# Unread products in TensorE's gaps: start, second local attention, router chains

## The chip, the cores and the metric

The kernel runs on all 8 cores of one Trainium2 chip; each core works on 16 of the 128 batches (512 tokens of width 128), and the cores exchange nothing. The metric is the time of one execution on the device, in microseconds, which is that of the slowest core. A core has TensorE (PE, matrix products), VectorE (DVE), ScalarE (ACT), GpSimd (POOL) and SyncE (SP, which issues the transfers). Each takes its instructions in their written order and waits on semaphores.

## The reference

Two transformer blocks, each with an attention and a mixture of experts, every part with a residual:

```python
x = x + _L0_attn_ref(_L0_cond_ref(x, cond_512, ...), ...)      # adapter, then softmax attention, 16 heads of 64
x = x + _L0_ffn_ref(_L0_cond2_ref(x, cond_512, ...), ...)      # modulated linear, then 8 experts top 2 + a shared one
x = x + _L1_attn_ref(_L1_cond_ref(x, cond_512, ...), ...)      # local attention over heads, then a recurrent attention
x = x + _L1_ffn_ref(_L1_cond2_ref(x, cond_512, ...), ...)      # generated linear, RMS norm, 8 experts top 2
```

The adapter projects down with weights that the condition scales, applies relu and projects up. `_L1_cond_ref` is two modulated linears around an attention among the 16 heads of each token. `_L1_attn_ref` keeps, for each head, a decayed sum of outer products of keys with keys and with values, and solves an 8x8 system with it at every token. Everything is float32.

## The kernel before

All sizes are per core. `attention_phase` does the first block's attention over four tiles of 128 tokens. It is a pipeline of turns t=-2 to 4: the adapter (A) and the norm for turn t+2, queries and keys (Bq) for tile t+1, scores (Cs) for tile t, output (Do) for tile t-1. Turn -2 has TensorE run the condition's gates, then down, fold, up, the sums with the residual (`a_pe` "down fold up sum xnT"), the transposition `normalized(0)` and `queries(0)`; between them it waits for VectorE and ScalarE. All weights and inputs come over one transfer queue; the tiles of x for the residual are issued last.

`mixing_phase` does the rest, in two chunks of 256 tokens (c=0, 1). Four mixtures of experts (chunk 0 and 1 of the first block, then of the second) are cut in units: `unit_up` makes two products of 128x256, L913 and L914, ScalarE applies silu, VectorE multiplies (`unit_mul`, L1652), `unit_down` (L929) makes four products of 128 columns (two by two), ScalarE scales and GpSimd adds. The functions `then` of each engine write out by hand how many units come between which steps. No planner is involved; the order in `then` is the order on the engine.

Names by step: `k_x2T`, `k_kx`, `k_scores` (L1038), `k_mix` (L1047) and `k_y` (L1054) are the local attention; `m_project` (L1060, L947), `m_gate_rank`, `m_forgets`, `m_states` (L1109) and `m_summed` (L1123, the sum over the solved systems) are TensorE's part of the recurrent attention. VectorE makes the eight-step elimination of the systems (`m_elimination(c)`, lines 1932 to 1968) and the substitution, written between the steps of the other chunk. `s_ogT` (L952), `s_x3T` (L1148, L1150), `s_t` (L1157, L1161), `s_z` (L947, L1167), `s_znT` (L952) and `s_r1` (L1177) are the router chain: output projection, generated linear, norm, transposition, router product; VectorE's `s_squares` is L2062. A chunk's router chain must be through before its last mixture starts.

L1300 is ScalarE's helper for all its operations, L1719 VectorE's product with a per-batch factor, L947 a helper for products by tile. In the chunk-1 part nothing stands between TensorE's steps:

```python
            k_x2T(1)
            k_kx(1)
            k_scores(1, 0)
            k_scores(1, 1)
            k_mix(1, 0, 0)
            k_mix(1, 0, 1)
            k_mix(1, 1, 0)
            k_mix(1, 1, 1)
            k_y(1)
            m_project(1)
```

## Time and profile before

| | us |
|---|---|
| median of 3 runs (lowest to highest) | 325.13 (325.01 to 325.3) |
| the profiled execution | 325.76 |
| its span on the slowest core, core 3 | 323.8 |
| spans of cores 0, 1, 2 | 322.8, 320.8, 320.4 |
| spans of cores 4, 5, 6, 7 | 322.5, 321.2, 321.5, 322.0 |

The span goes from a core's first instruction to its last; the time of an execution has some 2 us more around it. The profile is one execution, shown for its slowest core if no other is named. Busy time is summed by engine; a TensorE instruction is one pass, and a float32 product has two, so that 16 products read x32. A pass's length includes its way through the array, which overlaps the next pass. The granted clock (PEclk) is TensorE's, 1.00 for 2.4 GHz and 0.50 for 1.2; in a stretch it is a mean over the two levels. In a timeline the square brackets give how long the engine had been idle before the row, and who released it. Idle time of an engine that is not waited for costs nothing.

### The profile page before, as it was taken

The page shows a single profiled execution, that of the slowest core. Times are in us where ns is not written, and L with a number is a line of the kernel's source. Part 1 is how long each engine was busy: PE and PEld are TensorE (multiplying, and loading weights), DVE is VectorE, ACT ScalarE, POOL GpSimd, SP SyncE. Part 2 cuts the span into 40 slices and gives each one's busy share as a digit, 9 for nine tenths or more (in the row PEclk, how much of TensorE's full clock was granted, in tenths as well). Part 3 has the DMA queues.
Part 4 walks back from the last instruction along what each step waited for, and adds up shares of the span by engine and source line. Part 5 has one row for each costly group of instructions (what it writes and reads, how often), then busy time and mean ns, then how long its engine had stood idle before and what let it go on. Part 6 is the DMA issues. An engine that isn't in the chain of part 4 may idle for free.

```text
span 323.8 us, 5575 instructions; the slowest of 8 cores (320.4 to 323.8 us)
## 1 busy us (share of the span) xinstructions
PE 264.8 (82%) x1711; PEld 211.9 (65%) x1711; DVE 198.0 (61%) x428; ACT 125.8 (39%) x268; POOL 55.3 (17%) x70
## 2 busy tenths in 40 slices
PE   1659779898899999989999471978997699788994
PEld 1324546756688878789689362952995477667894
DVE  0117779796783527682890499768875998443431
ACT  1001433345754647723484212033333335034753
POOL 4012432314021140010501000020000003012123
PEclk9999989799999999999999776765799589799999
DMA  7998950000000002100000000000000000000000
GB/s 180 287 341 254 230 185 10 8 2 4 3 0 2 0 0 45 20 2 0 2 1 1 0 2 0 0 0 3 0 0 0 3 0 2 2 0 0 18 1 16
DMA packets 7672, 13.15 MB, mean 41 GB/s; under 512 B 4071, under 2 KB 6413, under 8 KB 6877
## 3 DMA queue, kind: packets, MB, share of 16 engines
q1 hardware_dynamic: 7645, 12.82, 13.8%
q8 instruction: 14, 0.23, 0.3%
q14 instruction: 13, 0.11, 0.1%
HBM read 12.31 MB, written 0.51 MB: 40 GB/s over the span
## 4 chain that ended last, share of the span: by engine, by line
PE 46%; DVE 18%; issue 11%; SPq 9%; ACT 7%; DMA 5%; POOL 1%; DVEq 1%; ACTq 0%; POOLq 0%
PE ps L1109 9%; SPq L2475 7%; PE ps L929 5%; PE ps L1047 5%; DMA shared<-x 5%; PE ps L913 5%; PE ps L914 4%; PE ps L1038 3%; PE ps L1123 3%; PE ps L947 3%; DVE shared L511 2%; ACT shared L1300 2%; PE ps L318 2%; ACT L1300 2%; DVE p_hid L1652 1%
## 5 line engine op out<-in xcount | busy, mean ns | idle before, releaser
L1652 DVE TENSOR_TENSOR p_hid<-p_sil,ps 128x256 f32<-128x256 f32 x68 | 27.6, 416 | 23.1 <-ACT p_sil L1300 23.1
L1300 ACT ACTIVATE p_sil<-ps 128x256 f32<-128x256 f32 x68 | 25.5, 385 | 32.3 <-PE ps L914 29.0
L1109 PE MATMUL ps<-shared,w_w 128*128 128x128 f32 x128 | 28.7, 396 | 0.7 <-ACT w_w L1300 0.7
L1109 PEld LDWEIGHTS ps<-shared,w_w 128*128 128x128 f32 x128 | 26.2, 219 | 3.6 <-issue 2.3
L230 PE MATMUL ps<-shared 128*128 128x512 f32 x48 | 25.6, 666 | 1.0 <-ACT shared L358 0.8
L929 PEld LDWEIGHTS ps<-w_w,p_hid 128*128 128x128 f32 x144 | 20.8, 191 | 6.1 <-issue 4.7
L1047 PE MATMUL ps<-w_ident,shared 128*128 128x128 f32 x128 | 17.6, 307 | 8.8 <-DVE shared L1835 8.8
L929 PE MATMUL ps<-w_w,p_hid 128*128 128x128 f32 x144 | 22.1, 278 | 2.4 <-DVE p_hid L1652 2.3
L1047 PEld LDWEIGHTS ps<-w_ident,shared 128*128 128x128 f32 x128 | 17.2, 222 | 9.2 <-issue 9.2
L1300 ACT ACTIVATE p_scaled<-ps,p_cw 128x128 f32<-128x128 f32 x68 | 21.0, 369 | 5.2 <-DVE p_cw L2096 2.9
L1300 ACT ACTIVATE shared<-ps 128x256 f32<-128x256 f32 (+4 forms) x28 | 12.4, 479 | 25.8 <-PE ps L947 9.4
L929 PEld LDWEIGHTS ps<-w_w_dn,p_hid 128*128 128x128 f32 x128 | 18.4, 192 | 5.7 <-issue 4.5
L913 PE MATMUL ps<-p_yT,w_w 128*128 128x256 f32 x72 | 22.0, 387 | 0.0
L914 PE MATMUL ps<-p_yT,w_w 128*128 128x256 f32 x72 | 21.4, 379 | 0.0
L929 PE MATMUL ps<-w_w_dn,p_hid 128*128 128x128 f32 x128 | 19.6, 280 | 1.9 <-DVE p_hid L1652 1.6
L913 PE MATMUL ps<-p_xnT,w_w_up 128*128 128x256 f32 x64 | 20.9, 411 | 0.0
L1584 POOL TENSOR_TENSOR p_res<-p_res,p_scaled 128x256 f32<-128x256 f32 x16 | 11.7, 730 | 51.8 <-ACT p_scaled L1300 51.6
L914 PE MATMUL ps<-p_xnT,w_w_up 128*128 128x256 f32 x64 | 20.4, 403 | 0.0
L1300 ACT ACT_TABLE_LOAD x13 | 16.7, 1283 | 5.4 <-DVE shared L1818 2.7
L1584 POOL TENSOR_TENSOR p_acc<-p_acc,p_scaled 128x256 f32<-128x256 f32 x16 | 12.0, 753 | 38.9 <-ACT p_scaled L1300 38.6
L230 PEld LDWEIGHTS ps<-shared 128*128 128x128 f32 x48 | 9.2, 210 | 10.7 <-issue 10.4
L914 PEld LDWEIGHTS ps<-p_yT,w_w 128*128 128x128 f32 x72 | 13.7, 190 | 1.8
(234 smaller groups left out, 487.2 us busy)
## 6 DMA issues: line engine op xcount, KB each, us to landing
w_w<-w SPq DMA_DIRECT2D x1, 2304.0 KB
w_w_up<-w_up SPq DMA_DIRECT2D x1, 2048.0 KB
shared<-w_qkv SPq DMA_DIRECT2D x1, 1536.0 KB, 9.2
late<-early_rows SPq DMA_DIRECT2D x1, 1183.0 KB, 13.5
w_w<-w SPq DMA_DIRECT2D x1, 1152.0 KB
w_w_dn<-w_dn SPq DMA_DIRECT2D x1, 1024.0 KB
shared<-w_out SPq DMA_DIRECT2D x1, 512.0 KB, 11.8
shared<-start SPq DMA_DIRECT2D x1, 353.0 KB, 3.2
```

Source lines behind the costliest of these rows:

```text
L230: last = nc.tensor.matmul(bank[:, j * 512:(j + 1) * 512], xnT[:, tile, :], w_qkv[:, part * INNER + j * 512:part * INNER + (j + 1) * 512], ...
L913: nc.tensor.matmul(bank[:, 0:CH], wa, x_in, start=True, stop=True)
L914: nc.tensor.matmul(bank[:, CH:2 * CH], wb, x_in, start=True, stop=True).then_inc(up, 1)
L929: last = nc.tensor.matmul(tile_(DOWN_BANKS[u // 2 % 2], n), tile_(hid[:, u % RING, :], n), weights, start=(which == 0 and n == 0), stop=(w ...
L947: last = nc.tensor.matmul(tile_(bank, n), tile_(lhsT, n), rhs, start=True, stop=True)
L1038: last = nc.tensor.matmul(bank, ident[:], prod[:, at:at + size], start=(d == 0), stop=(d == D1 - 1))
L1047: last = nc.tensor.matmul(tile_(M_BANK[0], n), prod[:, (n * H1 + o) * D:(n * H1 + o + 1) * D], ident[:], start=(o == 0), stop=(o == H1 - 1))
L1109: last = nc.tensor.matmul(state[:, h, :], blocks[:, n, first + h].rearrange("p b n -> p (b n)"), U_[:, n, :, first + h], start=True, stop= ...
L1300: return nc.scalar.activation(out_, in_, func, **kw)
L1584: tt(total, before, scaled[:, at % 2, :], ALU.add).then_inc(acc, 1)
L1652: tt(hid[:, u % RING, :], sil[:, u % RING, :], UP_BANK[u % RING][:, CH:2 * CH], ALU.mult).then_inc(mul, 1)
L2475: sp.dma_start(tile[:], dram[name]).then_inc(loaded, 16)
```

## The change

Two helpers named `keep_clock` issue products of 128x128 weights with 256 moving columns into a PSUM bank that is free at that place and that nobody reads before it is overwritten. In the first phase they read 256 columns of the tile `rot`, which VectorE sets to 1.0 first, with a semaphore `ones`; in the second the identity and the first expert's weights. There are 64: 17 in turn -2 and before it, 30 in chunk 1's local attention, 17 in the router chains and behind chunk 1's sums. All other instructions and waits stay as they are, in the same order.

```diff
+        def keep_clock(count):
+            for _ in range(count):
+                nc.tensor.matmul(psZ[:, 0:AT], rot[:, 0, 0:P], rot[:, 0, 0:AT], start=True, stop=True)
+        pe.wait_ge(ones, 1)
+        keep_clock(5)
         pe.wait_ge(loaded, LOADS)
...
     def vector(dve, mixing):
+        nc.vector.memset(rot[:, 0, 0:AT], 1.0).then_inc(ones, 1)
...
+        def keep_clock(bank, count):
+            for _ in range(count):
+                nc.tensor.matmul(ps[:, bank, 0:CH], ident[:], w13[:, 0, 0, :], start=True, stop=True)
...
             m_summed(1)
+            keep_clock(6, 2)
             units.to(49)
...
             s_z(1)
+            keep_clock(6, 2)
             units.to(52)
             units.flush(2)
             s_znT(1)
```

The other places show in TensorE's order. The start of turn -2, from the gates to the first transposition; before, `L220` and `L222` are the gates, `L273` down, `L282` fold, `L308` up, `L339` and `L340` the sums:

```order
L220 MATMUL ps<-shared 64x16
L222 MATMUL ps<-shared 128x16 x2
L273 MATMUL ps<-shared 64x256
L282 MATMUL ps<-shared 32x256
L308 MATMUL ps<-shared 128x256 x2
L339 MATMUL ps<-shared 128x128
L340 MATMUL ps<-shared 128x128
```

and now, where `L222` is the added product, `L228` and `L230` the gates, `L282` down, `L293` fold, `L321` up:

```order
L222 MATMUL ps<-shared 128x256 x5
L228 MATMUL ps<-shared 64x16
L230 MATMUL ps<-shared 128x16 x2
L222 MATMUL ps<-shared 128x256 x2
L282 MATMUL ps<-shared 64x256
L222 MATMUL ps<-shared 128x256
L293 MATMUL ps<-shared 32x256
L222 MATMUL ps<-shared 128x256
L321 MATMUL ps<-shared 128x256 x2
L222 MATMUL ps<-shared 128x256 x2
L354 MATMUL ps<-shared 128x128
L355 MATMUL ps<-shared 128x128
```

Five added products stand ahead of the gates, two behind them, and one or two behind each step.

TensorE in chunk 1's local attention, from the transposition on (`L952`), before:

```order
L952 MATMUL ps<-w_ident,p_acc 128x128 x2
L947 MATMUL ps<-w_kwT,shared 128x128 x2
L1038 MATMUL ps<-shared,w_ident 128x144 x16
L1047 MATMUL ps<-w_ident,shared 128x128 x32
L1054 MATMUL ps<-shared,w_owT 128x256
L1060 MATMUL ps<-w_wfb,shared 128x32 x2
```

and now, from behind the keys' product, with `L971` the added product, `L1061` the scores, `L1070` the mix, `L1077` the output product:

```order
L971 MATMUL ps<-w_w,w_ident 128x256 x6
L1061 MATMUL ps<-shared,w_ident 128x144 x16
L971 MATMUL ps<-w_w,w_ident 128x256 x14
L1070 MATMUL ps<-w_ident,shared 128x128 x8
L971 MATMUL ps<-w_w,w_ident 128x256
L1070 MATMUL ps<-w_ident,shared 128x128 x8
L971 MATMUL ps<-w_w,w_ident 128x256
L1070 MATMUL ps<-w_ident,shared 128x128 x8
L971 MATMUL ps<-w_w,w_ident 128x256
L1070 MATMUL ps<-w_ident,shared 128x128 x8
L971 MATMUL ps<-w_w,w_ident 128x256 x3
L1077 MATMUL ps<-shared,w_owT 128x256
```

The 32 products of the mix are cut in four with one added product between each two, 14 stand ahead of them and 3 behind; 3 more follow the output product.

TensorE in the router chain of chunk 0, before, from the last states (`L1109`) to `s_z`:

```order
L1109 MATMUL ps<-shared,w_w 128x128 x16
L952 MATMUL ps<-w_ident,shared 128x128 x2
L1148 MATMUL ps<-shared,w_wo 128x256
L1150 MATMUL ps<-w_wo,shared 128x128 x2
L1157 MATMUL ps<-p_x3T,p_Uw 30x32 x8
L1161 MATMUL ps<-p_acc,w_ident 128x128 x2
L947 MATMUL ps<-w_vmat,shared 128x128 x2
L1167 MATMUL ps<-w_vmat,shared 128x128 x2
```

and now, from the last states (`L1132`) on, with `L971` the added product:

```order
L1132 MATMUL ps<-shared,w_w 128x128 x16
L971 MATMUL ps<-w_w,w_ident 128x256 x2
L975 MATMUL ps<-w_ident,shared 128x128 x2
L971 MATMUL ps<-w_w,w_ident 128x256 x2
L1171 MATMUL ps<-shared,w_wo 128x256
L1173 MATMUL ps<-w_wo,shared 128x128 x2
L971 MATMUL ps<-w_w,w_ident 128x256 x2
L1180 MATMUL ps<-p_x3T,p_Uw 30x32 x8
L1184 MATMUL ps<-p_acc,w_ident 128x128 x2
L971 MATMUL ps<-w_w,w_ident 128x256 x2
L965 MATMUL ps<-w_vmat,shared 128x128 x2
L1190 MATMUL ps<-w_vmat,shared 128x128 x2
```

Two added products stand ahead of each of the four steps; four more follow `s_z`, and one the transposition after it.

## Rows read from the trace of the kernel before

**Rows 1.** The page: two engines' busy time, and the granted clock in 40 slices.

```profile
PE 264.8 (82%) x1711; PEld 211.9 (65%) x1711; DVE 198.0 (61%) x428; ACT 125.8 (39%) x268; POOL 55.3 (17%) x70
...
PEclk9999989799999999999999776765799589799999
```

**Rows 2.** Core 3 by stretch: length, busy us (instructions) by engine, PEclk, DMA.

```profile
core 3: us, PE busy (x) PEld busy (x) DVE busy (x) ACT busy (x) POOL busy (x), PEclk, DMA share, GB/s
200.75:211.60 10.85, 10.18 (x64) 10.01 (x65) 8.24 (x14) 0.00 (x0) 0.00 (x0) 0.73 0.00 0
211.60:217.03 5.43, 4.15 (x18) 3.76 (x18) 3.33 (x11) 1.63 (x5) 0.64 (x1) 0.67 0.00 0
244.64:250.28 5.64, 3.90 (x37) 3.10 (x35) 3.73 (x6) 2.48 (x6) 0.00 (x0) 1.00 0.00 0
250.28:276.95 26.67, 20.14 (x95) 16.26 (x95) 24.34 (x69) 9.53 (x26) 3.70 (x5) 0.81 0.01 2
```

**Rows 3.** Timeline of core 3, start: start, length (us), engine, line [idle <-releaser].

```profile
21.84 3.75 PE L230 MATMUL ps<-shared 128*128 128x512 f32 x4 [0.81 <-ACT shared L358]
...
28.63 1.99 PE L230 MATMUL ps<-shared 128*128 128x512 f32 x4
...
47.31 0.46 POOL L434 TENSOR_TENSOR shared<-shared 128x128 f32<-128x128 f32 x1 [1.42 <-DMA shared<-x]
```

**Rows 4.** Core 0, the loads of x: issue first and last, and landing.

```profile
L212 SPq DMA_DIRECT2D shared<-x x4: 328/380/1641, 31.3 to 62.9; - x4
...
DMA to landing us min/median/max: 1.8/8.3/15.1
```

**Rows 5.** Timeline of core 0 at the same place.

```profile
47.30 0.59 POOL L434 TENSOR_TENSOR shared<-shared 128x128 f32<-128x128 f32 x1
```

**Rows 6.** Chain of waits of core 3, last mixture: start, length (us), what.

```profile
298.38 0.43 PE ps L913 x2
```

**Rows 7.** Timeline of core 3, local attention of chunk 1.

```profile
182.37 0.88 PE L947 MATMUL ps<-w_kwT,shared 128*128 128x128 f32 x4 [0.82 <-DVE shared L1719]
...
186.42 5.68 PE L1038 MATMUL ps<-shared,w_ident 128*128 128x144 f32 x32 [3.18 <-DVE shared L1801]
...
193.11 1.01 DVE L1814 TENSOR_REDUCE shared<-shared 128x32 f32<-128x512 f32 x1 [0.17 <-ACT shared L1300]
...
200.75 10.18 PE L1047 MATMUL ps<-w_ident,shared 128*128 128x128 f32 x64 [8.64 <-DVE shared L1835]
...
211.03 0.42 DVE L1719 TENSOR_TENSOR shared<-ps,p_style 128x256 f32<-128x256 f32 x1 [2.23 <-PE ps L1047]
...
211.60 0.67 PE L1054 MATMUL ps<-shared,w_owT 128*128 128x256 f32 x2 [0.68 <-DVE shared L1719]
```

**Rows 8.** Timeline of core 0, the row reductions of chunk 1.

```profile
194.39 1.01 DVE L1814 TENSOR_REDUCE shared<-shared 128x32 f32<-128x512 f32 x1 [1.11 <-ACT shared L1300]
```

**Rows 9.** Timeline of core 1, the mix of chunk 1.

```profile
199.91 8.91 PE L1047 MATMUL ps<-w_ident,shared 128*128 128x128 f32 x64 [8.65 <-DVE shared L1835]
```

**Rows 10.** Timeline of core 3, router chain of chunk 0.

```profile
246.47 0.67 PE L1148 MATMUL ps<-shared,w_wo 128*128 128x256 f32 x2 [1.43 <-ACT shared L1300]
...
247.77 0.64 PE L1157 MATMUL ps<-p_x3T,p_Uw 128*30 128x32 f32 x16 [0.18 <-ACT p_x3T L1300]
...
249.02 0.68 PE L947 MATMUL ps<-w_vmat,shared 30*128 30x128 f32 x4
...
250.28 0.42 DVE L2062 TENSOR_REDUCE p_ms<-shared 128x2 f32<-128x256 f32 x1
```

**Rows 11.** Timeline of core 3, the sums of chunk 0 and of chunk 1.

```profile
234.15 3.69 PE L1123 MATMUL ps<-late,w_ident 128*128 128x256 f32 x16
...
276.95 5.38 PE L1123 MATMUL ps<-shared,w_ident 128*128 128x256 f32 x16 [2.05 <-DVE shared L2023]
```

**Rows 12.** Timeline of core 3, router chain of chunk 1.

```profile
284.03 0.41 DVE L1652 TENSOR_TENSOR p_hid<-p_sil,ps 128x256 f32<-128x256 f32 x1
...
294.28 1.62 PE L929 MATMUL ps<-w_w_dn,p_hid 128*128 128x128 f32 x12 [0.34 <-DVE p_hid L1652]
```

More of the change, by code:

```diff
@@ L157, in attention_phase @@
     ZEROED = 4
+    ones = sem("ones")
     s_pe = Steps(sem("setup_pe"), "gates")
@@ L223, in tensor @@
         last.then_inc(s_pe("gates"), 1)
+        keep_clock(2)
         pe.wait_ge(*s_act.done("ugb"))
@@ L274, in turn @@
                                  stop=True).then_inc(a_pe("down"), 1)
+                if t == -2:
+                    keep_clock(1)
             if Bq:
@@ L282, in turn @@
                 nc.tensor.matmul(psA[0:AH, AT:2 * AT], fold[:], gated[:], start=True, stop=True).then_inc(a_pe("fold"), 1)
+                if t == -2:
+                    keep_clock(1)
             mixing(t, "v")
@@ L310, in turn @@
                 last.then_inc(a_pe("up"), 1)
+                if t == -2:
+                    keep_clock(2)
             mixing(t, "y")
@@ L342, in turn @@
             if t == -2:
+                keep_clock(5)
                 normalized(0)
+                keep_clock(1)
                 queries(0)
@@ L1246, in then @@
             k_x2T(1)
+            keep_clock(2, 1)
             k_kx(1)
+            keep_clock(2, 6)
             k_scores(1, 0)
             k_scores(1, 1)
+            keep_clock(2, 14)
             k_mix(1, 0, 0)
+            keep_clock(2, 1)
             k_mix(1, 0, 1)
+            keep_clock(2, 1)
             k_mix(1, 1, 0)
+            keep_clock(2, 1)
             k_mix(1, 1, 1)
+            keep_clock(2, 3)
             k_y(1)
+            keep_clock(2, 3)
             m_project(1)
@@ L1265, in then @@
             m_states(1, 3)
+            keep_clock(7, 2)
             s_ogT(0)
+            keep_clock(7, 2)
             s_x3T(0)
+            keep_clock(7, 2)
             s_t(0)
+            keep_clock(7, 2)
             s_z(0)
+            keep_clock(6, 4)
             s_znT(0)
+            keep_clock(6, 1)
             s_r1(0)
```

## The prediction

> **What bounds the kernel now.** I read the page first, then the busy time by stretch, then the timeline of core 3 (the slowest) and the same places on the other cores; in each I ask who waits for whom. The busy shares [rows 1] say little by themselves: TensorE 82%, VectorE 61%. The line of the granted clock says more: it is down in the slices from 180 to 235 us and around 255 us, the places that the change fills. So the question is whether TensorE's speed decides the end there, and whether an extra product has room.
>
> Four stretches have different bounds.
>
> Start, 0 to 47 us. Four passes of 512 columns take 3.75 us at 21.84 us and 1.99 us at 28.63 [rows 3], so TensorE runs at half speed until about 25 us (the recorded clock begins later and shows 1.00). But GpSimd's x+b_out at 47.31 waited 1.42 us for the x transfer: on core 3 a faster start gains nothing. On core 0 the transfer lands 15.1 us after its issue at 31.3, at 46.4 [rows 4], and the same add starts at 47.30 [rows 5]: at most 0.8 us is to be had.
>
> Local attention of chunk 1, 181 to 217 us. VectorE interleaves it with chunk 0's elimination. TensorE is idle before the scores for 3.18 us, and before the mix for 8.64 [rows 7]. At full clock VectorE would be nearly the bound: its row reductions (L1814) waited 0.17 us on core 3 [rows 7], 1.11 on core 0 [rows 8]; its L1719 behind the mix waited 2.23 us for TensorE [rows 7].
>
> From 217 to 244.6 us and from 250.28 to 276.95 us VectorE is the bound: in the second stretch it is busy 24.34 of 26.67 us [rows 2], the rest being the short steps between dependent operations. TensorE's cold products of 251 to 261 us lie behind it and cost nothing. At both ends of that stretch the work goes hand to hand: router chain 0 (244.64 to 250.28 [rows 2]) ends in VectorE's L2062, which starts as soon as ScalarE's square is there and has the second elimination queued behind it; router chain 1 (282 to 297 us) releases the last mixture, which TensorE then streams to the end.
>
> **The change part by part.** Price of one added product (128 weight columns, 256 moving columns, two passes in fp32): the same shape of L913 takes 0.43 us of TensorE's time in a full stream [rows 6]; at half clock 0.86. There are 64: 17 in the start, 30 in chunk 1's attention, 17 in the router chains; 27.5 us at full clock. One adds nothing only if it ends before the next real operand is there. It adds no wait to another engine but the start's, where VectorE sets a tile to ones first, within the 5 us in which nothing else can run.
>
> Start (5+2+1+1+2+5+1). At full clock they fit; at half clock the five between sum and normalization take 4.3 us in a gap of about 3.2, a loss of 1.1. The best case is the transfer's bound: 0 on core 3, 0.8 on core 0. I take -0.2, ends -0.8 and +1.1.
>
> Chunk 1, up to the row reductions. The keys' product (L947, 0.88 us [rows 7]) takes half at full clock: 0.44 us, all of it passed on; then VectorE is the bound, with 0.17 us more. So -0.6 on core 3, and up to -1.5 on core 0 with its 1.11 us of waiting [rows 8]. The 6 products before the scores take 2.6 us of 3.18: hidden; at half clock 5.2, 2 us late.
>
> Chunk 1, the mix. 64 passes of 128 columns, at a quarter of 0.43 us each, are 6.85 us; the three products between its parts add 1.29, and the three after it another 1.29, while the way over VectorE's L1719 to the output product (L1054) takes 0.8 us from the last pass (0.57 of them from L1719's start [rows 7]). From the mix's start to L1054 that is 9.4 to 9.6 us, with the clock full. Before it is 211.60-200.75=10.85 on core 3 [rows 7], whose clock was down for more than half of it (mean 0.73 [rows 2]); on core 1 the mix takes 8.91 us [rows 9], so 9.6 to L1054. So the added products eat what the clock gives on a usual core, and 1.3 us are left on core 3.
> And the clock will not be full there. The 14 products (6.0 us) start when the scores end: those start 0.44 us earlier than 186.42 [rows 7] and take 3.9 us at full clock (32 passes of 144 columns), so they end at 189.9 and the 14 near 195.9, and the mix can start at 200.75-0.6=200.15. That leaves TensorE idle for over 4 us. Rows 11 show what a shorter hole does: after 2.05 us of idleness the sums of chunk 1 took 5.38 us in place of the 3.69 of chunk 0's, because the clock fell while they ran. A cold 3 us in the mix cost 1.5 us more. Usual core: -0.7+1.5=+0.8. Core 3: -0.6, then 9.5+1.5 (or +3, if as long as now) against 10.85, so +0.15 to +1.6, then the projections after it at full clock -1.3 (12 passes of 128 columns, each 0.107 us less, out of 5.43 us to the norms [rows 2]): -1.7 to -0.3. The time is that of the slowest of eight; another core takes core 3's place. I take 0, ends -3.2 (clock full throughout: -0.6-1.3-1.3) and +1.8. Behind it VectorE is the bound again and passes the shift on one for one.
>
> Router chain 0 (2,2,2,2,4,1). The first pair is hidden, because ScalarE first keeps the last states. From ogT's issue at 244.64 (0 here): pair to 0.86, ogT to 1.07, second pair to 1.93 against x3T's start at 1.83 [rows 10]: 0.1 late. x3T and two base products, 0.86: 2.79; pair: 3.65, against L1157 at 3.13: 0.52 late. L1157 and L1161 (0.64 us [rows 10] less its drain, and 0.43; 1.0): 4.65; pair: 5.51, against L947 at 4.38 [rows 10]: 1.13 late, and L2062 with it, less a tenth of slack. So +1.0 on the path at full clock, +2.7 at half. The 4 and the 1 are hidden behind the norm and the copy. In exchange the first products of mixture 2 run at full clock, which gains 0, since VectorE is the bound there.
>
> Chunk 1's sums (L1123): TensorE's idle 2.05 us before them stay as they are: 0; -1.7 if the clock should hold.
>
> Router chain 1 (2 after the sums, 2 after the base). The first pair puts unit 48's products 0.86 us later; its activation had hardly any slack, and VectorE's product for it (284.03 [rows 12]) is queued in front of the norm steps: +0.55. The second pair delays unit 51, whose second product is the last thing that the twelve passes of L929 (294.28 [rows 12]) wait for, and the transposition for the router stands behind these: +0.85. Both at a clock that is full already (1.00 in that part of the page's line), so nothing comes back.
>
> Sum: -0.2+0+1.0+0+0.55+0.85=+2.2. On the profiled execution: span 323.8+2.2=326.0, its time 325.76+2.2=328.0. The three runs lie 0.6 lower (325.13); since core 3 was 1.0 us behind the next core in that profile and loses least, I take 0.3 off: **327.0 us**.
>
> **A rule that speaks for the change, and one against.** The trace says that gaps cost clock [rows 11]. "TensorE: Matmul & The Clock Gate" of the Trainium skill, under "Why this matters for your kernels", tells one to leave no idle holes between bursts; filled gaps would then keep 2.4 GHz, which is the first rival. The same page of the Trainium skill (Part 1) has a peak-current limit that takes a die to 13/16 of the clock once three of its cores run dense products. By it the sum would be 6 us more (rival 4); the recorded levels of this trace are 0.5 and 1 alone, with eight cores busy, so it disagrees so far.
>
> **Rivals.**
> 1. The clock holds everywhere on the filled stretches, L1123 included. Core 3: -0.2-3.2-1.7+2.4=-2.7, so 325.13-2.7=322.4 us. Core 0 comes to nearly the same (its reductions -1.5, mix -0.1, sums -1.7, start -0.8, plus 2.4: 322.8-1.7=321.1 span). For it: the filled gaps are long ones. Against it: over 4 us still empty before the mix, and L1123's gap unfilled. Chance 0.14.
> 2. It holds in the mix but not at L1123: core 3's span 323.8-1.0, core 0's 322.8+0.0 to +0.2, so 323.0, 0.8 less than now: 324.3 us, within 324.0 to 325.7. For it and against it: the same as for rival 1. Chance 0.19, half of it faster and half the same.
> 3. The added products themselves run at half clock on the slowest core, in router chain 0 (+1.7 more) and in chunk 1 (up to +1.8). It decides where the clock is already down when ogT or the scores come, so that filling lengthens the gap it fills. 327.0+1.7 to 3.5, about 330. For it: the clock does fall around here in the page's line [rows 1]; against it: an engine kept busy gets it back. Chance 0.12.
> 4. Denser work on all cores brings a lower level (by the limit above). The TensorE-bound end would show it most: the last 25 us, from 298.38 [rows 6] on. With the level of that page of the Trainium skill that is an estimate of 25/0.81-25=6 us, so 333 us. No row speaks for it. Chance 0.03.
>
> Forecast: 0.52, by itself 325.9 to 328.3.
>
> **How the numbers follow.** About 0.2% (0.65 us) is what a measurement of this kernel tells from no change. Faster: rival 1 and half of rival 2, 0.23. Same: the other half and the forecast's edge, 0.13. Slower: the rest of the forecast and rivals 3 and 4, 0.64. The range 323.8 to 329.4 leaves out most of rival 1, half of rival 3 and rival 4.
>
> **What would show it.** GpSimd's x+b_out starts at 47.3 on core 3 as now; L1814's counterpart no longer waits for ScalarE; clock down at some moment of the mix on most cores; 9.5 to 11.5 us from mix to output product; L2062's counterpart 6.6 us (5.64 now) behind ogT's old place, with about 1 us of VectorE idle before it; about 1.4 us more from the end of chunk 1's sums to the last mixture's first product. If the x transfer lands earlier, or the clock is full in every mix, or L2062's counterpart does not wait, the forecast is wrong.

## The result, and the profile of the changed kernel

The changed kernel takes 329.95 us (median of four runs, 328.76 to 330.5) against 325.22 (four runs, 325.01 to 325.33): ratio 1.0141, 95% interval 1.0113 to 1.017. The forecast was 327.0, its range ended at 329.4. Executions that a whole die at a lower clock disturbed, or that lie over 1.5% above the fastest of their kernel, are left out of all times here and below.

The page of the profiled execution (330.05 us) is that of core 0, with a span of 326.6 us. Busy time, and the granted clock in 40 slices (as in [rows 1]):

```profile
PE 282.4 (86%) x1839; PEld 229.6 (70%) x1839; DVE 198.6 (61%) x429; ACT 125.5 (38%) x268; POOL 55.5 (17%) x70
...
PEclk9999998799999999999999997995999898978999
```

TensorE is 17.6 us busier, and the clock is fuller (the two lines are of different cores, 3 and 0): of the low slices from 180 to 235 us those at 196 to 204 and at 220 to 229 us are left, and about 255 us an 8 stands in place of the 5. The time went up all the same. The spans of four of the cores (in the profile of before 322.8, 320.8, 320.4 and 323.8):

```profile
core 0: 326.6 us, clock 0.953
core 1: 323.2 us, clock 0.968
core 2: 324.2 us, clock 0.963
core 3: 324.3 us, clock 0.968
```

To find the place I set the same steps of both traces side by side on all eight cores. Each row is the time from one start to the next, median of eight cores:

| stretch (lines of before) | before | changed |
|---|---|---|
| gates L220 to queries(0) L230 | 16.67 | 13.27 |
| to GpSimd's x+b_out L434 | 24.25 | 24.67 |
| to the first unit L913 | 36.35 | 36.67 |
| to the product ahead of chunk 0's elimination, L1926 | 97.45 | 97.78 |
| to chunk 1's row reductions L1814 | 12.69 | 11.54 |
| to the mix L1047 | 7.64 | 7.68 |
| to the output product L1054 | 9.66 | 11.45 |
| to the sums of chunk 0, L1123 | 21.72 | 21.35 |
| through router chain 0 to L2062 | 16.13 | 17.79 |
| to L2030, behind the sums of chunk 1 | 32.21 | 31.96 |
| through router chain 1 to its L1177 | 14.32 | 16.06 |
| to the end of GpSimd's last add | 24.77 | 24.77 |

Medians of stretches do not add up to the change of the mean span, which is +2.4 us (321.9 to 324.2). Means over the cores do: -2.0 up to the elimination, -1.1 from there to the mix, +2.0 from the mix to the output product, -0.2 from there to the sums of chunk 0, +1.2 through router chain 0, +0.35 to behind the sums of chunk 1, +2.1 through router chain 1 (1.74 on seven cores, 4.9 on core 0).

**Start.** Core 3, timeline (start, length, what, idle before and releaser); the counterparts of before are in [rows 3]:

```profile
1.61 4.61 PE L222 MATMUL ps<-shared 128*128 128x256 f32 x10 [1.61 <-DVE shared L462]
...
6.14 0.39 PE L228 MATMUL ps<-shared 64*64 64x16 f32 x2
...
16.07 2.32 PE L222 MATMUL ps<-shared 128*128 128x256 f32 x10
...
20.58 1.96 PE L239 MATMUL ps<-shared 128*128 128x512 f32 x4 [0.37 <-ACT shared L375]
...
44.94 0.46 POOL L451 TENSOR_TENSOR shared<-shared 128x128 f32<-128x128 f32 x1 [2.21 <-DMA shared<-x]
```

The queries' passes take 1.96 us in place of 3.75: the clock is up at 10.9 us, where half clock lasted until about 25. The gates pay for it, since they wait until the five added products end (6.14 us), where they started at 5.16 on this core before (in the mean of the cores 5.68 before, 6.06 now). GpSimd's add again waits for the x transfer, longer than before (2.21 us in place of 1.42), and now it does so on all eight cores, where before core 3 was the only one. The transfer itself lands 2.4 us earlier on this core in this profile.

**Chunk 1's attention.** Core 3, the same view; before in [rows 7]:

```profile
180.67 0.68 PE L965 MATMUL ps<-w_kwT,shared 128*128 128x128 f32 x4 [0.35 <-DVE shared L1758]
...
184.53 4.16 PE L1061 MATMUL ps<-shared,w_ident 128*128 128x144 f32 x32 [0.59 <-DVE shared L1840]
...
188.52 6.21 PE L971 MATMUL ps<-w_w,w_ident 128*128 128x256 f32 x28
...
198.64 3.65 PE L1070 MATMUL ps<-w_ident,shared 128*128 128x128 f32 x16 [3.92 <-DVE shared L1874]
...
202.57 1.95 PE L1070 MATMUL ps<-w_ident,shared 128*128 128x128 f32 x16
...
208.79 1.46 PE L971 MATMUL ps<-w_w,w_ident 128*128 128x256 f32 x6
...
210.09 0.59 PE L1077 MATMUL ps<-shared,w_owT 128*128 128x256 f32 x2
```

The keys' product (L965) and the scores run at full clock. TensorE then stands idle for 3.92 us before the mix, and the mix's first quarter takes 3.65 us where each of the others takes 1.95: the clock fell. By stretch, with the same core's start of the sums' wait (columns as in [rows 2]):

```profile
core 3: us, PE busy (x) PEld busy (x) DVE busy (x) ACT busy (x) POOL busy (x), PEclk, DMA share, GB/s
198.64:210.09 11.45, 11.45 (x77) 11.14 (x78) 8.53 (x15) 0.00 (x0) 0.00 (x0) 0.85 0.01 1
242.55:249.88 7.33, 7.33 (x54) 5.87 (x53) 3.73 (x7) 2.59 (x6) 0.00 (x0) 1.00 0.00 0
249.88:277.37 27.49, 20.52 (x104) 16.49 (x104) 24.59 (x69) 9.39 (x26) 3.60 (x5) 0.94 0.01 1
```

The mix has a granted clock of 0.85 in place of 0.73 and still takes 11.45 us in place of 10.85 on this core, 9.54 to 9.70 on the seven others.

**Router chain 0.** Core 3, before in [rows 10]:

```profile
243.65 1.03 PE L971 MATMUL ps<-w_w,w_ident 128*128 128x256 f32 x4
...
244.58 0.67 PE L1171 MATMUL ps<-shared,w_wo 128*128 128x256 f32 x2
...
245.53 1.03 PE L971 MATMUL ps<-w_w,w_ident 128*128 128x256 f32 x4
...
246.49 0.55 PEld L1180 LDWEIGHTS ps<-p_x3T,p_Uw 128*30 128x30 f32 x16 [0.33 <-issue]
...
247.63 1.03 PE L971 MATMUL ps<-w_w,w_ident 128*128 128x256 f32 x4
...
248.59 0.52 PEld L965 LDWEIGHTS ps<-w_vmat,shared 30*128 30x128 f32 x4 [0.33 <-issue]
...
249.88 0.42 DVE L2101 TENSOR_REDUCE p_ms<-shared 128x2 f32<-128x256 f32 x1 [1.82 <-ACT shared L1339]
```

Each step stands behind a pair. From a pair's issue to the next step it takes 0.96 us (245.53 to 246.49), and L2101 (L2062 before) waits 1.82 us for ScalarE where it did not wait.

**Sums and router chain 1.** Core 3, before in [rows 11, 12]:

```profile
277.37 3.69 PE L1146 MATMUL ps<-shared,w_ident 128*128 128x256 f32 x16 [2.12 <-DVE shared L2062]
...
280.90 1.03 PE L971 MATMUL ps<-w_w,w_ident 128*128 128x256 f32 x4
...
283.50 0.42 DVE L1691 TENSOR_TENSOR p_hid<-p_sil,ps 128x256 f32<-128x256 f32 x1 [0.64 <-ACT p_sil L1339]
...
295.10 0.42 DVE L1691 TENSOR_TENSOR p_hid<-p_sil,ps 128x256 f32<-128x256 f32 x1 [1.04 <-ACT p_sil L1339]
```

The sums are at full clock on this core now (3.69 us, 5.38 before); on four of the eight they still take 5.38, before on five. The product of unit 48 waits 0.64 us and that of unit 51 1.04 us. Core 0 had more to bear, its chain 1:

```profile
286.90 0.41 PE L975 MATMUL ps<-w_ident,shared 128*128 128x128 f32 x2 [0.64 <-DVE shared L2095]
...
288.04 0.67 PE L1171 MATMUL ps<-shared,w_wo 128*128 128x256 f32 x2 [0.73 <-ACT shared L1339]
...
289.34 0.92 PE L1180 MATMUL ps<-p_x3T,p_Uw 128*30 128x32 f32 x16 [0.18 <-ACT p_x3T L1339]
...
290.19 1.22 PE L1184 MATMUL ps<-p_acc,w_ident 128*128 128x128 f32 x4
...
293.34 2.08 PE L971 MATMUL ps<-w_w,w_ident 128*128 128x256 f32 x4
...
295.21 1.06 PE L931 MATMUL ps<-p_xnT,w_w_up 128*128 128x256 f32 x2
```

At 289.34 us, right after TensorE had stood idle for 0.64, 0.73 and 0.18 us between short steps, the clock falls and stays at half for nearly 7 us; the added pair takes 2.08 us. The other cores have the same waits here without a fall, so these waits alone do not explain it. This core needs 19.20 us for the stretch that takes the others 16.06, and it is the slowest.

### The profile page after: what moved, and what is told of

The parts are those of the page before. It is cut to its first block, busy times and chain, and to the rows that moved or that the text cites. A ratio compares the mean times of both kernels' runs of the same rounds, so it can differ in the third digit from the quotient of the medians.

```text
span 326.6 us, 5833 instructions; the slowest of 8 cores (323.0 to 326.6 us)
## 1 busy us (share of the span) xinstructions
PE 282.4 (86%) x1839; PEld 229.6 (70%) x1839; DVE 198.6 (61%) x429; ACT 125.5 (38%) x268; POOL 55.5 (17%) x70
## 4 chain that ended last, share of the span: by engine, by line
PE 49%; DVE 17%; issue 12%; SPq 8%; ACT 7%; DMA 4%; DVEq 1%; POOL 0%; ACTq 0%; POOLq 0%
PE ps L1132 9%; SPq L2514 6%; PE ps L931 5%; PE ps L947 5%; PE ps L1070 5%; PE ps L932 5%; DMA shared<-x 4%; PE ps L971 3%; PE ps L1146 3%; PE ps L333 2%; PE ps L239 2%; ACT L1339 2%; DVE shared L529 1%; ACT p_sil L1339 1%; ACT shared L1339 1%
## 5 line engine op out<-in xcount | busy, mean ns | idle before, releaser
L1132 PE MATMUL ps<-shared,w_w 128*128 128x128 f32 x128 | 28.7, 396 | 5.1 <-ACT w_w L1339 5.1
L1132 PEld LDWEIGHTS ps<-shared,w_w 128*128 128x128 f32 x128 | 26.3, 226 | 7.1 <-issue 5.9
L947 PEld LDWEIGHTS ps<-w_w_dn,p_hid 128*128 128x128 f32 x128 | 19.1, 196 | 7.6 <-issue 6.2
L971 PE MATMUL ps<-w_w,w_ident 128*128 128x256 f32 x94 | 24.3, 396 | 0.0
L239 PE MATMUL ps<-shared 128*128 128x512 f32 x48 | 23.1, 610 | 0.6 <-ACT shared L375 0.4
L1339 ACT ACTIVATE shared<-ps 128x256 f32<-128x256 f32 (+4 forms) x28 | 12.3, 478 | 23.3 <-PE ps L965 7.8
L931 PE MATMUL ps<-p_xnT,w_w_up 128*128 128x256 f32 x64 | 20.6, 406 | 0.0
L1070 PE MATMUL ps<-w_ident,shared 128*128 128x128 f32 x128 | 16.7, 292 | 4.1 <-DVE shared L1874 4.1
L1070 PEld LDWEIGHTS ps<-w_ident,shared 128*128 128x128 f32 x128 | 16.3, 206 | 4.9 <-issue 4.6
L932 PE MATMUL ps<-p_xnT,w_w_up 128*128 128x256 f32 x64 | 19.6, 389 | 0.0
L971 PEld LDWEIGHTS ps<-w_w,w_ident 128*128 128x128 f32 x94 | 17.6, 199 | 2.2 <-issue 0.2
## 6 DMA issues: line engine op xcount, KB each, us to landing
late<-early_rows SPq DMA_DIRECT2D x1, 1183.0 KB, 11.5
```

The lines of the kernel that those rows point to most:

```text
L239: last = nc.tensor.matmul(bank[:, j * 512:(j + 1) * 512], xnT[:, tile, :], w_qkv[:, part * INNER + j * 512:part * INNER + (j + 1) * 512], ...
L931: nc.tensor.matmul(bank[:, 0:CH], wa, x_in, start=True, stop=True)
L932: nc.tensor.matmul(bank[:, CH:2 * CH], wb, x_in, start=True, stop=True).then_inc(up, 1)
L947: last = nc.tensor.matmul(tile_(DOWN_BANKS[u // 2 % 2], n), tile_(hid[:, u % RING, :], n), weights, start=(which == 0 and n == 0), stop=(w ...
L971: nc.tensor.matmul(ps[:, bank, 0:CH], ident[:], w13[:, 0, 0, :], start=True, stop=True)
L1070: last = nc.tensor.matmul(tile_(M_BANK[0], n), prod[:, (n * H1 + o) * D:(n * H1 + o + 1) * D], ident[:], start=(o == 0), stop=(o == H1 - 1))
```

## Experiments

Besides the time I give the **mean of the cores' spans** against that of the kernel before in the same call, over the kept runs of both. Its standard error is 0.15 to 0.3 us, and 0.4 for the changed kernel. It is sharper than the time (the spans of the kernel before scatter around it with a standard deviation of 0.9 to 1.7 us, and its median time by call from 325.3 to 327.8) and says more of the usual core; the ratio says what the slowest does. "Fall" is a stretch of TensorE's granted clock at 0.50.

### One part alone

Each keeps one group of added products of the change and drops the others, as here for router chain 1:

```diff
-            keep_clock(7, 2)
             s_ogT(0)
...
             m_summed(1)
             keep_clock(6, 2)
...
             s_z(1)
             keep_clock(6, 2)
```

> Only the 17 products of the start; chunk 1 and the router chains as before. Forecast's term: -0.2 us, because the x transfer was taken as fixed. Theory A (the parts add, each with the length that its stretch shows in the trace of the changed kernel): the queries come 3 us earlier, the first x add 2.3 us earlier, and 0.9 us of that is given back because the clock's fall near 54 to 61 us lasts 6.8 us in place of 3.4; with 0.3 more up to the diagonal of chunk 0 the total is -1.1 us, 324.1 us. Theory B (what the parts do depends on where the clock's falls come, so a shift by itself moves them): the early gain is the same, but the falls in the attention of chunk 1 and in router chain 0 land elsewhere and the slowest core's total lies anywhere from -2 to +1 us, with a wider spread of the runs than the 0.3 us of before.

> Only the 30 products of chunk 1's local attention. Forecast's term: 0 (-3.2 to +1.8). Theory A: the row reductions come 0.5 to 1.7 us earlier than before, from the mix to the output product it takes 1.8 us more with one 3.4 us period at half clock and 2.8 with two, so the norm steps of chunk 1 come 0.9 us later than before on a usual core, 1.5 on the worst; router chain 0 and the rest as before: +1.0 us, 326.2 us. Theory B: with the start unshifted the 14 products before the mix do not meet a fall, the mix runs at full clock, and the total is -0.7 to 0 us.

> Only the 13 products of router chain 0. Forecast's term: +1.0 us. Theory A: the squares' sum comes 1.67 us later behind chunk 0's sums on the cores whose clock was full in this chain before, 0.4 on those whose clock was down (their chain had cost 1.3 more before); VectorE loses another 0.6 near the middle of the second elimination, where its unit products wait for ScalarE: +2.0 us, 327.2 us. Theory B (the added products keep the clock in the following units and this repays it): +0.5 us or less.

> Only the two pairs behind chunk 1's sums and in router chain 1. Forecast's term: +1.4 us (0.55 and 0.85). Theory A: +1.7 us (0.86 and 0.87, each pair in full), 326.9 us, and the clock full throughout this stretch. Theory B: the clock falls inside router chain 1 on some core, as it did on one core of the changed kernel for 6.8 us and 3.2 us of time: +3 us or more on the slowest core.

| alone | ratio to before (95%) | mean of the spans |
|---|---|---|
| start | 1.0007 (0.9969 to 1.0045) | -0.5 |
| attention of chunk 1 | 1.0007 (0.9978 to 1.0035) | +0.35 |
| router chain 0 | 0.9977 (0.9948 to 1.0005) | -0.3 |
| chunk 1's sums and router chain 1 | 1.0086 (1.0052 to 1.0119) | +2.2 |

The start gains 3.4 us up to the queries and gives most of it back: x+b_out comes only 0.7 to 2.7 us earlier on seven cores and 0.4 later on one, the fall near 54 to 61 us is longer than before's (0.2 to 1.1 us), and the later falls move. That is half of theory A's -1.1 and within theory B's range. The attention alone takes 11.9 us from mix to output product, as theory A said; its total lies between theory A's +1.0 and theory B's 0. Router chain 0 takes 17.79 us in place of 16.13, as theory A said, and yet the total does not rise: theory A's +2.0 is refuted. The clock stays full on seven of eight cores from 230 us until the last mixture is nearly through, so that chunk 1's sums take 3.69 us on all eight cores, where five of them took 5.38 before; and three cores had a cold chain 0 before, which now costs them 0.4 us more and not 1.67. Core 0 of this kernel, timeline:

```profile
276.21 3.69 PE L1134 MATMUL ps<-shared,w_ident 128*128 128x256 f32 x16 [2.04 <-DVE shared L2040]
```

Router chain 1 alone is most of the loss. All eight cores take 1.74 us more in it; one of them falls to half clock there for 3 us more (theory B's case), and two show something else in the last mixture (at the end of this section).

### The whole, and without one part

> The changed kernel itself again, beside the next three on one chip. Theory A (the parts add): the mean over the cores' spans is the sum of what the four parts alone gave against before, -0.5+0.35-0.3+2.2=+1.8 us. Theory B (they interact): the four first profiles of it gave +2.3 us on that mean against the kernel before; if it stays there, half a microsecond or more belongs to no part alone.

> The changed kernel without the two pairs behind chunk 1's sums and in router chain 1. Theory A (each pair costs its own length, whatever stands before): 1.73 us less than the changed kernel beside it on every core, and 3 us less on the slowest, because no core falls to half clock in router chain 1. Theory B (the fall in that chain comes from the shift of the grid of falls by the other parts): a core at half clock there in the profile all the same, and only 1.7 us less.

> The changed kernel without the 13 products of router chain 0. Theory A (in the whole they do not keep the clock behind them, as one fall lies in chunk 1's sums anyway, so they cost their 1.7 us less what a chain at half clock costs): 0.5 to 1.5 us less than the changed kernel on the mean of the spans, +1.5 to +2.5 against before. Theory B (they repay as they did alone): as the changed kernel or above it, +2.8 or more against before.

> The 30 products of the attention and the 13 of router chain 0, nothing else. Alone they moved the mean of the cores' spans by +0.35 and -0.3 us. Theory A (they add): 0 us on that mean. Theory B (chain 0 pays for itself only where the clock then stays full until behind chunk 1's sums; the attention's products move the falls so that one lies in these sums again): the squares' sum 1.7 us later than with the attention alone on most cores, the sums of chunk 1 at half clock (1.7 us longer) on most, mean of the spans +1.5 to +2.5 us against before.

| kernel | ratio to before (95%) | mean of the spans |
|---|---|---|
| changed, again (four runs) | 1.0156 (1.0103 to 1.0209) | +3.3 |
| without router chain 1 | 1.0069 (1.0042 to 1.0095) | +1.8 |
| without router chain 0 | 1.0076 (1.0049 to 1.0103) | +1.7 |
| attention and router chain 0 only | 1.0089 (1.0069 to 1.011) | +2.6 |

The parts do not add. The clearest case is attention and router chain 0: +0.05 by addition, +2.6 together. Of the whole it is less sure: alone the parts sum to +1.8, together they give +3.3 here, but the four runs of the result have a mean span of 324.8 us, +2.3 against the 322.5 of the kernel before in the call of the parts. By the difference of two calls chain 0 costs 3.25-1.73=1.5 us in the whole (give or take 0.5), near its full length, while alone it paid for itself. The traces show a part of the reason, in the number of cores on which chunk 1's sums run at half clock (5.38 us): before 5 of 8; with the attention alone 0, with chain 0 alone 0, with both 3; without chain 0 0, without chain 1 7, changed 4 in one profile and 7 in the other (of an execution of 334.88 us, which is not among the four). What the attention's or chain 0's products give there by themselves (1.7 us on five cores) is to be had once, and chain 0's shift of 1.7 us behind the attention's products puts these sums back on a fall. Core 3 of the kernel with attention and chain 0, the same sums:

```profile
278.80 5.38 PE L1134 MATMUL ps<-shared,w_ident 128*128 128x256 f32 x16 [2.04 <-DVE shared L2048]
```

For the attention with chain 0 theory B holds in size (+2.6 where it gave at most +2.5), but its reason only in part: three cores and not most have cold sums. In its profile the mean span is +2.25 against before: +2.0 from mix to output product, +1.2 through chain 0, -0.8 to the row reductions and -0.2 in all the rest. In the stretch to behind the sums of chunk 1 it gets 0.1 us back, where each part alone got 1.05. For the kernel without chain 1 theory A holds on the usual core (-1.5 us), and the slowest gains 3 us (326.6 in place of 329.65, medians of the slowest spans), since no core falls there. Without chain 0 it is 1.5 less and +1.7 against before, as theory A said.

### What the attention's term is made of

The edit with 22 and none; the other two make one half of it each.

```diff
             k_scores(1, 1)
-            keep_clock(2, 14)
+            keep_clock(2, 22)
             k_mix(1, 0, 0)
-            keep_clock(2, 1)
             k_mix(1, 0, 1)
-            keep_clock(2, 1)
             k_mix(1, 1, 0)
-            keep_clock(2, 1)
             k_mix(1, 1, 1)
-            keep_clock(2, 3)
             k_y(1)
-            keep_clock(2, 3)
             m_project(1)
```

> Attention of chunk 1 alone, with 1, 6 and 22 products where 1, 6 and 14 stood, and none in or behind the mix. Theory A (the hole of over 4 us before the mix makes the clock fall inside it, and the six products in and behind the mix are pure cost): the clock is full in the mix, from mix to output product 7.7 to 8.2 us (before 9.6, with all thirty products 11.4 to 12.3), and the norm steps come 2.5 to 3 us earlier than before; total -1.5 to -2.5 us, as far as router chain 0 does not fall to half clock in turn. Theory B (VectorE or the mix's own waits hold it): 9.6 us or more from mix to output product, the total within 0.5 us of before less the 1.2 us that the scores gain.

> The attention alone with 1, 6 and 14 products and none in or behind the mix: the six are taken away, the hole of 4 us stays. Theory A (the hole makes the clock fall in the mix, and that is the larger part): a fall at the start of the mix on all cores, 9.9 to 10.3 us from mix to output product (8.5 with 22, 9.6 before), mean of the spans -0.5 to -1.3 us against before. Theory B (the six were the whole loss, a gap of 4 us does no harm): 8.5 us as with 22, and -2.5 us or more.

> The attention alone with 1, 6 and 22 products and the six in and behind the mix (and three behind the output product) as in the changed kernel: the hole is filled, the six stay. Theory A: the clock is full in the mix, 9.4 to 9.8 us from mix to output product (8.5 without the six, 11.4 with 14 and the six), mean of the spans -1 to -2 us. Theory B (the hole is not what costs): 11 us or more, and the mean above before.

| attention alone, with | mix to output product, us | ratio to before (95%) | mean of the spans |
|---|---|---|---|
| nothing (before) | 9.66 | | |
| 14 and the nine in and behind | 11.86 | 1.0007 (0.9978 to 1.0035) | +0.35 |
| 14, none | 9.69 | 0.9989 (0.9958 to 1.0021) | -1.2 |
| 22 and the nine | 9.81 | 0.9956 (0.9929 to 0.9983) | -1.6 |
| 22, none | 8.48 | 0.994 (0.9903 to 0.9977) | -2.8 |

One timeline row of each mix, core 0, with 14 and none, with 22 and none, and with 22 and the nine (its first and last quarter):

```profile
199.32 9.01 PE L1058 MATMUL ps<-w_ident,shared 128*128 128x128 f32 x64 [3.90 <-DVE shared L1849]
```

```profile
199.58 7.38 PE L1058 MATMUL ps<-w_ident,shared 128*128 128x128 f32 x64 [0.46 <-DVE shared L1849]
```

```profile
199.54 2.02 PE L1058 MATMUL ps<-w_ident,shared 128*128 128x128 f32 x16 [0.48 <-DVE shared L1854]
...
206.27 1.95 PE L1058 MATMUL ps<-w_ident,shared 128*128 128x128 f32 x16
...
208.06 1.46 PE L959 MATMUL ps<-w_w,w_ident 128*128 128x256 f32 x6
```

With the hole filled the idle time ahead of the mix is 0.5 us in place of 3.9 and all 64 passes run at full clock. The hole costs 1.2 us (9.69-8.48) without the products in and behind the mix and 2.05 (11.86-9.81) with them, since with them some cores fall twice (11.46 us with one fall, 12.3 to 12.4 with two). Those products cost 1.3 us (9.81-8.48) with the hole filled and 2.2 (11.86-9.69) with it open. Both causes stand; on the mean of the spans the hole is 1.6 to 1.95 us and the products 1.2 to 1.55, too close for theory A's "the larger part", while theory B (no harm by the hole) is refuted. The best of the four is faster than the kernel before.

### Only where TensorE waits anyway

```diff
             keep_clock(7, 2)
             s_ogT(0)
-            keep_clock(7, 2)
+            keep_clock(7, 1)
             s_x3T(0)
-            keep_clock(7, 2)
             s_t(0)
-            keep_clock(7, 2)
             s_z(0)
```

> Router chain 0 alone, with 2 and 1 products ahead of the transposition and of the output projection, none ahead of the generated linear and of the norm's product, 4 and 1 behind them (8 in place of 13). Theory A (the pairs ahead of these two steps only cost, and the rest is enough to keep the clock after the chain): the squares' sum comes 0.1 us later behind the sums of chunk 0 than before (1.7 with all), the clock is full from 246 us on and in the sums of chunk 1 (1.7 us won there): mean of the cores' spans -1.3 us or more. Theory B (only the full set keeps the clock): a fall in 245 to 280 us on most cores, mean within 0.5 us of before.

> The attention's 1, 6 and 22 and the 13 of router chain 0. With the attention filled alone the sums of chunk 1 already ran at full clock on seven of eight cores. Theory A (chain 0's products repay only by that clock): now they cost their 1.7 us in full, the mean of the spans is -1.1 us against before. Theory B (they repay by something else too, such as units at full clock): -2.5 us or more.

Cut to what hides, router chain 0 takes 16.29 us (0.16 more than before, near the 0.1 expected), but falls come at 257 to 267 us and again in the sums of chunk 1, on seven of eight cores: ratio 1.0029 (0.9996 to 1.0063), mean +0.8. Theory B's falls are there, and the mean is worse than its 0.5: the 1.7 us ahead of the steps are at once the price and what keeps the clock. Beside the filled mix the full chain 0 gives 1.0018 (0.9996 to 1.0041) and a mean of +0.1, where the filled mix alone gave -2.8: there the sums were at full clock on all eight cores without it, so it costs its 1.7 us and more than theory A's sum, with falls in the sums on three cores and in chain 1 on one of them. On these three and a fourth core of the same die the granted clock is 0.81 for 2.0 to 3.5 us just before, which may have a part in it; it was not tried.

### The best version, and the start

> The start's 17 products and the attention's 1, 6 and 22, no others. Theory A (they add): -0.5 and -2.8 on the mean of the spans, -3.3 us; time 2.4 us under the kernel before. Theory B (a shift of the start moves the falls, and one lands in the mix, in the sums or in router chain 1): -1.5 us or less on the mean, with a wider spread of the cores.

> As the start with the filled attention, but three products ahead of the gates in place of five. Theory A (the last two of the five only hold up the gates, whose weights land near 5.2 us while the five end at 6.2): gates near 5.3 to 5.5 us, the clock up by 11 us as with five, and 0.3 to 0.8 us less than with five at the first transposition. Theory B (the five are needed for the clock): the clock comes up by 14 us or later and the start gains less than with five.

> The start and the filled attention, and in router chain 1 one product ahead of the transposition and two ahead of the output projection, in waits of 0.65 and about 0.9 us of TensorE. Theory A (on a core in eight or so the clock falls in this chain because TensorE has just stood in these waits; filling them keeps it up): no core at half clock between 280 and 293 us in the profile, the chain at most 0.2 us longer, and the time 0.3 to 1 us less than without them, since the slowest core is often the one that fell. Theory B (the waits are not what makes it fall): a core in the eight or so at half clock there as before, and the time equal or 0.2 us more.

> The start and the filled attention once more, as the kernel without the three products of the run before. By its first measurement the ratio to before is 0.991; a core at half clock in router chain 1 in about one profile of eight cores.

Start and filled attention together: 0.9907 (0.9872 to 0.9942), mean -3.9, and again 0.9908 (0.9877 to 0.9939), mean -3.6. They add, and the mean is below that of either alone. Its page (slowest core 318.9 us):

```profile
PE 275.5 (86%) x1803; PEld 223.5 (70%) x1803; DVE 198.1 (62%) x429; ACT 125.6 (39%) x268; POOL 55.4 (17%) x70
...
PEclk9999999699999999999999999976898599978998
```

With three products ahead of the gates in place of five the ratio is 0.9921 (0.9901 to 0.9942), the mean -3.1. Theory A holds on two cores of eight; on four the clock comes up and falls again from 8 to 18 us, on two it comes up only at 19 to 21 us. Core 1 of it:

```profile
core 1: us, PE busy (x) PEld busy (x) DVE busy (x) ACT busy (x) POOL busy (x), PEclk, DMA share, GB/s
5.00:8.00 3.00, 1.86 (x10) 1.38 (x10) 0.00 (x0) 1.38 (x3) 0.00 (x0) 1.00 0.73 177
8.00:18.00 10.00, 9.69 (x24) 5.61 (x25) 1.54 (x3) 0.54 (x3) 0.00 (x0) 0.50 0.97 319
18.00:22.00 4.00, 3.06 (x16) 2.43 (x15) 1.47 (x6) 0.00 (x0) 1.00 (x4) 0.96 0.95 300
```

Filling the waits in router chain 1 gave 0.9921 (0.9893 to 0.995) and the same mean, -3.6. No core of its profile falls in this chain, and two of eight do in the kernel beside it, but such a fall shows in 13 of 152 cores' profiles of this study in all (4 of 32 with the change's pairs in chain 1, 9 of 120 without), so one profile decides nothing: this one is inconclusive. (Its three products lie in the bank of the open sum for the generated linear and alter it; the other steps are as they were.)

### A third level of the clock

In two profiles at first, and in three more later, two neighbouring cores had 0.81 for nearly the whole last mixture, which then took 2.9 us longer. In two others it shows for 2.0 to 3.5 us between 272 and 280 us: on two neighbouring cores with attention and chain 0, on all four of a die with the filled mix and chain 0. Attention alone, core 0 and core 2:

```profile
core 0: us, PE busy (x) PEld busy (x) DVE busy (x) ACT busy (x) POOL busy (x), PEclk, DMA share, GB/s
296.00:302.00 6.00, 5.36 (x31) 4.93 (x32) 2.45 (x9) 4.17 (x11) 1.45 (x2) 1.00 0.08 22
304.00:322.00 18.00, 17.53 (x90) 15.63 (x90) 5.57 (x15) 8.04 (x25) 4.34 (x6) 0.81 0.00 1
```

```profile
304.00:315.00 11.00, 11.00 (x69) 10.12 (x68) 3.57 (x10) 5.94 (x19) 3.58 (x5) 1.00 0.01 2
```

It need not be the change's doing: the kept runs of the kernel before have such pairs of cores too, with a mean clock of 0.922 in place of 0.934 and spans near 325 in place of 322. Whether it is more frequent with the change was not tried. It blurs single times.

## Why the prediction was wrong

The forecast of +2.2 us on core 3's span and 327.0 us missed: the time was out of the range, and rivals 1 to 4 were not it either. By its own steps:

- **Start, -0.2: near in size alone (-0.5), with one input taken as fixed that is not.** The x transfer bounds the add, as the prediction said, with the start's products even on all eight cores. But "on core 3 a faster start gains nothing" took its landing as given, and that varies: 43.6 to 47.2 us before, 43.0 to 44.8 in the first profile of the changed kernel, 44.8 to 46.5 in the second. So up to the elimination the mean of the cores gains 2.0 us in the first and 0.4 in the second. The rest of the queries' gain goes to the later gates (0.4 us), a longer fall and, from the first unit on, 0.3 us that I have not traced.
- **Up to the row reductions, -0.6 to -1.5: right**, -1.15.
- **The mix, 0: the mechanism right, the value taken for it too low.** The clock fell there on all eight cores, because of the empty 4 us; in the mean the stretch is 2.0 us longer and the whole of chunk 1's attention up to the sums of chunk 0 0.65. From mix to output product it took 11.45 us on five cores and 12.3 to 12.5 on three, where 9.5 to 11.5 was forecast. The prediction had +0.8 for a usual core, close to the 0.65, and then took 0 by the argument of core 3; but seven of the eight are usual cores, and one of them ended last.
- **Router chain 0, +1.0: mis-sized, 1.66** (1.2 in the mean, as three cores were cold there before). A pair costs 0.96 us and not 0.86 where a step with other weights follows, and the short steps between are 0.1 longer each.
- **"Cold products of 251 to 261 us lie behind it and cost nothing": right alone**, but the term was priced without what the chain's products do to the sums behind them. That is where they repay, and it depends on the other parts.
- **Chunk 1's sums, 0: about right in the mean** (five cores cold before, four and seven after); on core 3 it was -1.7.
- **Router chain 1, +0.55 and +0.85: mis-sized, 0.87 and 0.87.** Neither pair had any slack. "Both at a clock that is full already" failed in four of the 32 core profiles with these pairs, by 3.1 us.
- **The step that put it out of the range is the last: from the sum for core 3 to the time of the slowest of eight**, with "I take 0.3 off", because core 3 had been the slowest by 1.0 us and loses least. Core 3 itself rose by 0.5 us and not by 2.2; core 0 rose by 3.8 and ended last, by the fall in its router chain 1. In the two profiles the mean of the spans went up by 2.4 us, close to the sum of 2.2, but by luck: the early x transfer gave 1.8 us more than forecast and hid that the attention, router chain 0, the sums and chain 1 together cost 4.3 and not 2.4. The slowest core stands 2.4 above the mean in place of 1.9, and 3.45 us in place of 1.96 lie outside the span: 2.4+0.4+1.5 is the profiles' difference of 4.3, where the forecast had 2.2. In the second measurement, without that luck, the parts are +3.3, +1.8 and +0.35. Every fall that hits some cores and not others widens the eight, and the time is the widest. I had summed for one core and moved it down. What makes the time outside the span longer stays open; it is 2.2 to 2.5 us in the kernels with the start's products, 2.0 to 2.2 in those without and 2.7 in that with chain 1's alone.

On the rule that fills holes ("TensorE: Matmul & The Clock Gate" of the Trainium skill, "Why this matters for your kernels"): the trace agrees at the mix, where filling the hole gave 1.2 us at no cost, and in router chain 0 keeping the clock cost as much as it gave. The lower level of 13/16 on the same page of the Trainium skill (Part 1) does appear, as 0.81, in seven of the nineteen profiles: in six on two cores of a die and in one on all four. Where it lasted through the last mixture it cost 2.9 us where rival 4 had 6, and none of the changed kernel's two profiles shows it.

## What to carry to other kernels

An unread product is free only in a wait that is longer than it; count issue to issue (0.96 us a pair here, not 0.86) and fill such a wait to its end, since 6 us of products followed by 4 us of nothing bought nothing in the mix (9.69 us to the output product, 9.66 before), and 22 products, to the end of the wait, bought 1.2. Put none between steps that hand work on unless the runs show that they pay, and judge by the mean over the cores and by the slowest apart: a change that helps the usual core by moving clock falls about can still lose on the slowest.

## What the runs showed that was not expected

- With five products from 1.6 us on the granted clock was up by 5 to 11 us and stayed on all cores of the first profile, and on 60 of 64 in the eight profiles with them; with three it did on two of eight.
- Work put in at one place moves the falls of later places: the attention's products alone, some 65 us ahead of them, left none in chunk 1's sums on eight cores, and together with chain 0's there were three.
- The 0.81 level on neighbouring cores, 2.9 us for the last mixture.
- The x transfer, issued last behind the weights, landed between 43.0 and 44.8 us in the changed kernel's first profile, 44.8 and 46.5 in its second and between 43.6 and 47.2 before; why was not tried.
